# Orders of their own for the first and last groups of a pipelined kernel, and matmuls without a result ahead of TensorE's waits

## Chip, cores and metric

One Trainium2 chip, one core. The metric is the device time of one execution in microseconds (us), median of the runs.

## What is computed

Two layers of an audio tower over x of shape (128, 125, 128): 128 sequences, 125 steps, 128 channels. Cut to what matters:

```python
h = cosine_conv(x, taps=9)            # A: 117 steps x 64 features; dot / norm, times a sigmoid gate
h = h + B(ln(h))                      # B: causal linear attention without softmax, 8 heads
#   qs = s Q_h; Omega = tril(qs s^T); r = sum_h Omega (s E_h^T)
h = h + C(ln(h))                      # C: shared MLP + top 2 of 4 experts
h = h + D(ln(h))                      # D: softmax attention in windows of 64, 8 heads of 8
out = h + F(ln(h))                    # E: top 2 of 16 experts (64-128-64), F: layernorm of its result, gamma, beta
```

`cosine_conv` convolves with a 9x128x64 kernel and divides by the norm of the patch. All of it is in float32.

## The kernel before

The 128 sequences are worked on in NG = 32 groups of G = 4 sequences (N = 468 columns). Each group goes through the stages A (convolution), B, C, D, E (experts) and F (norm and store). Each stage is cut into steps, such as `B.omega.2`: stage, step, and its index within the group (one per sequence for B and D, one per pair of experts for E).

Everything is written by hand per engine, with semaphores between the engines. The order of work of each engine is a table, `ORDER` (L81): one iteration of a software pipeline, each step with a lag in groups. `B.omega.0+2` means that iteration `it` does this step for group `it - 2`. `run` (L368) writes iterations 0 to 8 out (those steps whose group exists), then a hardware loop of 23 iterations, then eight iterations more. So in the first and last groups an engine meets the loop's order with holes in it. I call the iterations written out ahead of the loop the fill, and those behind it the drain.

Names that matter here:
- A on TensorE (PE): `load` (L470) turns x in, `power` (L476) sums the norms and waits for VectorE's `x_lo` (L997), `conv` (L485) is 15 matmuls, `out` (L494) turns the result back. ScalarE (ACT) makes `x_hi` (L766).
- B: `feat` turns normed values (L502), `query` (L536) two steps, then for each of four sequences `omega` (L546, masked by VectorE at L1063) and `zed` (L553, copied by ScalarE at L839). `r` (L561), `out` (L568). An omega step waits for the copy of the zed step before it, a zed step for the mask: all use the same two PSUM banks.
- C: `feat`, `gate` (L584), `rows` (L611), `h1` (L595), `hs`, `h2`, `h2s`, `mlp` (L637), `out` (L568). SyncE spreads the weights over partitions by DMA through HBM (L407, L418).
- D: `feat`, `qk` (L645), `v` (L653), then for four sequences `score` (L664, L665), `flip` (L672), `mix` (L682), then `project` (L693) and `out` (L568). GpSimd (POOL) makes `k_head` (L1225).
- E: `feat`, `gate` (L703), `rows` (L611), `in` (L711, one per pair of experts, scaled by VectorE at L1171, relu by ScalarE at L941), `out` (L726), `fold` (L733).
- `late_weights`: work on weights that is done once. On ScalarE L753 and L755, on VectorE L973 to L985; `run` puts it behind iteration 1 on both.
- `e_in[1]` and `bc[0]` are PSUM banks: the second of E's in-matmuls, and the first of B's and C's.

The steps of TensorE that matter most:

```python
def omega_step(n, b):
    if b == 0:
        pe.wait_ge(q_made, n(2))
    else:
        pe.wait_ge(om_masked, n(4, b))
        pe.wait_ge(z_made, n(4, b))
```

Of the kernel before, what the change touches and what calls it, by code (L numbers as in the profile page):

```python
# [24 lines left out]
B, LX, CIN, TAPS, F = 128, 125, 128, 9, 64  # L25
L = LX - TAPS + 1
G = 4
NG = B // G
# [40 lines left out]
N_FIRST = PLAIN_AT["q0"][0]  # L69
# [39 lines left out]
}  # L109

STAGES = 1 + max(int(word.split("+")[1]) for words in ORDER.values() for word in words.split())


def schedule(name, it):
# [34 lines left out]
def tower(nc, x, split_w, plain_w, exact_w, last_w, out):  # L149
    with ExitStack() as ctx:  # L150
# [21 lines left out]
        def pl(name, a=0, n=None, rows=slice(0, 128)):  # L172
            at, w = PLAIN_AT[name]
            return plain[rows, at + a:at + a + (n or w)]
# [193 lines left out]
        def run(eng, name, steps, late=None):  # L368


            def iteration(it):
                known = {}
                for stage, step, k, lag in schedule(name, it):
                    steps[stage + "." + step](Group(eng, it, lag, known), k)

            for t in range(STAGES):
                iteration(t)
                if t == 1 and late:
                    late()
            with eng.Fori(STAGES, NG) as it:  # L380
                iteration(it)
            for t in range(NG, NG + STAGES - 1):
                iteration(t)

        block = ctx.enter_context(nc.Block())

# [68 lines left out]
        def _(pe):  # L455
            mm = nc.tensor.matmul
            turn = nc.tensor.transpose
            ident = pl("ident")
            pe.wait_ge(first_loaded, 16)
            pe.wait_ge(conv_split, 1)  # L460

# [9 lines left out]
                last.then_inc(x_turned, 1)  # L471

            def power(n, k):
                pe.wait_ge(x_lo_made, n())
                pe.wait_ge(sq_summed, n())
                mm(p_conv[tok, 508:512], pl("band", rows=slice(0, LX)), sq_sum[0:LX, :], start=True,  # L476
                   stop=True).then_inc(energy_sum, 1)
# [59 lines left out]
                last.then_inc(q_psum, 1)  # L537

            def omega_step(n, b):
                if b == 0:  # L540
                    pe.wait_ge(q_made, n(2))
                else:
                    pe.wait_ge(om_masked, n(4, b))
                    pe.wait_ge(z_made, n(4, b))
                for par, rows in enumerate(halves):
                    last = mm(bc[par][tok, 0:NP0 * L], feats["B"][rows, b * L:(b + 1) * L],  # L546
                              queries[rows, b * NP0 * L:(b + 1) * NP0 * L], start=True, stop=True)
                last.then_inc(om_psum, 1)

            def zed_step(n, b):  # L550
                pe.wait_ge(om_masked, n(4, b + 1))
                for par, rows in enumerate(halves):
                    last = mm(bc[0][rows, 0:NP0 * L], normed["B"][tok, b * F:(b + 1) * F],  # L553
                              omega[tok, par * NP0 * L:(par + 1) * NP0 * L], start=True, stop=True)
                last.then_inc(z_psum, 1)
# [7 lines left out]
                last.then_inc(res_psum["B"], 1)  # L563

            def turn_result(n, s, to):
                pe.wait_ge(res_made[s], n())
                for j in range(2):
                    last = turn(to[tok, j * 128:(j + 1) * 128], result[s][:, j * L:(j + 1) * L], ident)  # L568
                last.then_inc(res_turned[s], 1)
# [135 lines left out]
                last.then_inc(lg_psum["E"], 1)  # L705

            def expert_in(n, j):
                pe.wait_ge(e_relu, n(NPAIR, j))
                pe.wait_ge(e_scaled, n(NPAIR, j + 1))
                for i, rows in enumerate(halves):  # L710
                    last = mm(e_in[i][:, 0:N], pl("w1e", j * 128, 128, rows), scaled[j % 4][rows, :], start=True, stop=True)  # L711
                last.then_inc(e_psum, 1)
# [629 lines left out]
```

## Time and profile before

| | us |
|---|---|
| median of 3 runs | 1825.63 (1823.22 to 1828.27) |
| the profiled execution: its own time | 1827.41 |
| the profiled execution: its span | 1825.5 |
| TensorE busy | 1736.3 (95%) |
| weight loads (beside TensorE's matmuls) | 884.1 (48%) |
| VectorE busy | 1246.3 (68%) |
| ScalarE busy | 1001.0 (55%) |
| GpSimd busy | 415.3 (23%) |
| mean granted clock of TensorE | 0.968 |

The page is of one execution. Times in it count from the span's start; L numbers are lines of the kernel before. A line of the timeline gives start, duration, engine, line, operation, what it writes and reads, how many instructions are merged, and in brackets how long the engine was idle before it and what released it. A float32 matmul shows as two instructions, so x4 is two matmuls. Durations of pipelined matmuls overlap, so a step's length is read from its merged row.

### The profile page before, as it was taken

The numbers are of one execution on the slowest core, as the hardware profiler recorded it, in microseconds if no ns is written. First come the engines' busy times: TensorE is split into PE (matmuls) and PEld (weight loads), VectorE is DVE, ScalarE is ACT, GpSimd is POOL, SyncE is SP. The second block draws the span as 40 slices with busy tenths as digits, with TensorE's granted clock in tenths as the row PEclk, the third lists the DMA queues.
The fourth block names the chain that finished last, engine by engine and source line by source line (L and its number), as shares of the span: only waits on it lengthen the run. The fifth ranks groups of instructions, "written<-read, shape, count | busy, mean of one in ns | idle before, by whom it ended". The sixth has DMA issues, their size and how long they took to land. (4 is left out here: it accounts for less than half of the span.)

```text
span 1825.5 us, 40868 instructions
## 1 busy us (share of the span) xinstructions
PE 1736.3 (95%) x13344; PEld 884.1 (48%) x13344; DVE 1246.3 (68%) x3335; ACT 1001.0 (55%) x1956; POOL 415.3 (23%) x431
## 2 busy tenths in 40 slices
PE   5678899999999999999999999999999999999886
PEld 3234445555555455555554555555555555544431
DVE  3236677777777777777777777777777777776652
ACT  2134465565655655565556556555565665555542
POOL 1001122222212122222221222212222222122221
PEclk7569999999999999999999999999999999999997
DMA  2000221222222212222222121222211212222222
GB/s 96 6 17 18 61 62 37 49 53 52 62 62 62 56 37 53 45 58 62 62 62 49 40 58 41 62 62 62 62 44 41 62 41 62 58 58 58 59 47 52
DMA packets 82253, 95.54 MB, mean 52 GB/s; under 512 B 23952, under 2 KB 81680, under 8 KB 82064
## 3 DMA queue, kind: packets, MB, share of 16 engines
q1 hardware_dynamic: 82192, 94.76, 23.0%
q8 instruction: 34, 0.56, 0.1%
q14 instruction: 27, 0.22, 0.0%
HBM read 89.70 MB, written 5.03 MB: 52 GB/s over the span
## 5 line engine op out<-in xcount | busy, mean ns | idle before, releaser
L711 PE MATMUL p_in<-scaled,plain 64*128 64x468 f32 x1024 | 275.4, 593 | 6.6 <-ACT hid_e L941 5.0
L941 ACT ACTIVATE hid_e<-p_in 128x936 f32<-128x936 f32 x256 | 242.2, 946 | 57.8 <-PE p_in L711 52.8
L726 PE MATMUL p_out<-hid_e,plain 128*64 128x468 f32 x1024 | 251.7, 571 | 0.1
L1171 DVE TENSOR_TENSOR scaled<-featsE,w_allE 128x468 f32<-128x468 f32 x256 | 176.2, 710 | 83.1 <-ACT featsE L825 69.6
L1063 DVE TENSOR_TENSOR omega<-p_bc,plain 117x936 f32<-117x936 f32 x128 | 144.8, 1131 | 128.1 <-PE p_bc L546 127.7
L1214 POOL TENSOR_TENSOR norm<-energy,half 117x4 f32<-117x4 f32 x32 | 32.3, 1009 | 825.1 <-DVE energy L1003 825.1
L546 PE MATMUL p_bc<-queries,featsB 64*117 64x468 f32 x512 | 142.1, 616 | 7.7 <-ACT zed L839 6.3
L553 PE MATMUL p_bc<-omega,normedB 117*64 117x468 f32 x512 | 133.3, 600 | 13.2 <-DVE omega L1063 13.0
L1225 POOL TENSOR_TENSOR k_head<-k_win,plain 128x512 f32<-128x512 f32 x128 | 129.8, 1046 | 68.4 <-ACT k_win L904 68.4
L664 PE MATMUL p_win<-k_head,q_bd 128*128 128x512 f32 x256 | 138.5, 623 | 0.1
L839 ACT ACTIVATE zed<-p_bc 128x468 f32<-128x468 f32 x128 | 72.1, 564 | 111.2 <-PE p_bc L553 111.0
L1150 DVE TENSOR_REDUCE neg_max<-p_win 128x8 f32<-128x512 f32 x128 | 87.7, 685 | 49.6 <-PE p_win L665 49.6
L726 PEld LDWEIGHTS p_out<-hid_e,plain 128*64 128x64 f32 x1024 | 62.7, 136 | 110.2 <-issue 107.0
L878 ACT ACTIVATE hid<-p_bc,plain 128x468 f32<-128x468 f32 x128 | 76.4, 648 | 72.3 <-PE p_bc L595 72.3
L711 PEld LDWEIGHTS p_in<-scaled,plain 64*128 64x128 f32 x1024 | 92.8, 187 | 38.2 <-ACT hid_e L941 15.3
L665 PE MATMUL p_win<-exact 128*128 128x512 f32 x128 | 102.2, 798 | 0.0
L1153 DVE TENSOR_TENSOR shifted<-p_win,neg_max 128x512 f32<-128x512 f32 x128 | 88.6, 692 | 9.6
L1158 DVE RECIPROCAL inv_sum<-p_win 128x64 f32<-128x64 f32 x128 | 70.5, 551 | 31.0 <-PE p_win L682 30.5
L672 PEld LDWEIGHTS p_win<-plain,shifted 128*128 128x128 f32 x512 | 58.8, 140 | 56.3 <-issue 49.7
L935 ACT ACTIVATE probs_t<-p_win 128x512 f32<-128x512 f32 x128 | 76.1, 594 | 13.8 <-PE p_win L672 11.1
L672 PE MATMUL p_win<-plain,shifted 128*128 128x128 f32 x512 | 80.2, 279 | 0.0
L795 ACT ACTIVATE featsB<-p_bc 64x468 f32<-64x468 f32 x32 | 17.8, 555 | 113.1 <-PE p_bc L502 113.1
(207 smaller groups left out, 3348.6 us busy)
## 6 DMA issues: line engine op xcount, KB each, us to landing
w_allE<-w_dramE SPq DMA_DIRECT2D x128, 468.0 KB, 6.5
w_allC<-w_dramC SPq DMA_DIRECT2D x128, 117.0 KB
x_in<-x_dram SPq DMA_DIRECT2D x32, 250.0 KB
out_dram<-y_out SPq DMA_DIRECT2D x32, 117.0 KB
plain<-plain_dram SPq DMA_DIRECT2D x1, 2175.0 KB, 10.3
w_dramE<-w_rowsE SPq DMA_DIRECT2D x32, 29.2 KB, 1.8
w_biasE<-w_dramE SPq DMA_DIRECT2D x32, 29.2 KB, 8.6
h_all<-last_dram SPq DMA_DIRECT2D x1, 520.0 KB, 11.3
```

The source lines that it names most:

```text
L546: last = mm(bc[par][tok, 0:NP0 * L], feats["B"][rows, b * L:(b + 1) * L], queries[rows, b * NP0 * L:(b + 1) * NP0 * L], start=True, stop=True)
L553: last = mm(bc[0][rows, 0:NP0 * L], normed["B"][tok, b * F:(b + 1) * F], omega[tok, par * NP0 * L:(par + 1) * NP0 * L], start=True, stop=True)
L664: mm(win[0], q_bd[:, b * 128:(b + 1) * 128], k_head[:, b * 512:(b + 1) * 512], start=True, stop=False)
L665: mm(win[0], ex("query"), ex("rel"), start=False, stop=True).then_inc(s_psum, 1)
L672: last = turn(win[1][:, p * 128:(p + 1) * 128], shifted[:, p * 128:(p + 1) * 128], ident)
L711: last = mm(e_in[i][:, 0:N], pl("w1e", j * 128, 128, rows), scaled[j % 4][rows, :], start=True, stop=True)
L726: last = mm(p_out[rows, 0:N], pl("w2e", e * F, F), hid_e[j % 2][:, i * N:(i + 1) * N], start=(j == 0), stop=(j == NPAIR - 1))
L941: fn(hid_e[j % 2][:, :].rearrange("p (i n) -> p i n", i=2), p_in[:, :].rearrange("p (i c) -> p i c", i=2)[:, :, 0:N], ACT.Relu).then_inc(e ...
L1063: v.tensor_tensor(omega[tok, :].rearrange("u (q p t) -> u q p t", q=2, p=NP0), p_bc[tok, :].rearrange("u (q c) -> u q c", q=2)[:, :, 0:N]. ...
L1153: v.tensor_tensor(shifted[:, :].rearrange("q (h k) -> q h k", h=NH1), by_head, neg_max[:, :].unsqueeze(2).to_broadcast([128, NH1, WS]), AL ...
L1171: v.tensor_tensor(scaled[j % 4][:, :], feats["E"][:, :], w_all["E"][:, j * N:(j + 1) * N], ALU.mult)\
L1225: last = g.tensor_tensor(k_head[:, b * 512:(b + 1) * 512].rearrange("f (h k) -> f h k", h=NH1), k_win[:, b * WS:(b + 1) * WS].unsqueeze(1) ...
```

## The change

The tables `FILL` and `DRAIN` are new: for each engine they list the steps ahead of the loop and behind it, one by one, each with its group (`@0` is group 0, `@-1` the last). They hold the same steps as before. `late` in a table places `late_weights`. The loop and its table `ORDER` stay as they are.

TensorE gets `warm`: matmuls of the identity with the constants, whose result is never read, ahead of a step's waits. It is called in `power` (groups 0 and 1, two each, 429 columns), `omega_step` and `zed_step` (groups 0 and 1, one each), `turn_result` (B: groups 0 and 1, C and D: group 0) and `expert_in` (last group, 216 columns): 24 in the fill, 8 in the drain.

```diff
+FILL = {
...
+    "pe": (
+        "A.load.0@0 A.power.0@0 A.conv.0@0 A.out.0@0 A.load.0@1 A.power.0@1 B.feat.0@0 A.conv.0@1 B.query.0@0 "
...
+DRAIN = {
...
-            for t in range(STAGES):
-                iteration(t)
-                if t == 1 and late:
-                    late()
+            def listed(words, base):
+                for word in words.split():
+                    if word == "late":
+                        late()
+                        continue
+                    word, g = word.split("@")
+                    stage, step, k = word.split(".")
+                    steps[stage + "." + step](Group(eng, base + int(g), 0, {}), int(k))
+
+            listed(FILL[name], 0)
             with eng.Fori(STAGES, NG) as it:
                 iteration(it)
-            for t in range(NG, NG + STAGES - 1):
-                iteration(t)
+            listed(DRAIN[name], NG)
...
+            def warm(n, groups, to, times=1, width=N_FIRST):
+
+                if isinstance(n.index, int) and n.index in groups:
+                    for _ in range(times):
+                        mm(to[:, 0:width], ident, plain[:, 0:width], start=True, stop=True)
+
...
             def power(n, k):
+                warm(n, (0, 1), e_in[1], 2)
                 pe.wait_ge(x_lo_made, n())
...
             def omega_step(n, b):
+                warm(n, (0, 1), e_in[1])
...
             def zed_step(n, b):
+                warm(n, (0, 1), e_in[1])
...
             def turn_result(n, s, to):
+                warm(n, (0, 1) if s == "B" else (0,), e_in[1])
...
             def expert_in(n, j):
+                warm(n, (NG - 1,), bc[0], 1, 216)
```

Where rows move, first on TensorE at the end of B of group 0. Before (L546 and L553 are omega and zed, L561 r, L568 out, L470 and L476 load and power of group 2, L485 conv):

```order
L546 MATMUL p_bc<-queries,featsB 117x468 x2
L553 MATMUL p_bc<-omega,normedB 64x468 x2
L561 MATMUL p_bc<-zed,plain 64x234 x8
L568 MATMUL p_bc<-plain,resultB 117x128 x2
L470 MATMUL p_conv<-plain,x_in 128x125 x4
L476 MATMUL p_conv<-sq_sum,plain 117x4
```

Now (L761 and L769 are omega and zed, L683 load, L670 the matmul without a result, L690 power, L777 r, L785 out, L716 the features of group 1):

```order
L761 MATMUL p_bc<-queries,featsB 117x468 x2
L683 MATMUL p_conv<-plain,x_in 128x125 x4
L670 MATMUL p_in<-plain 128x429
L769 MATMUL p_bc<-omega,normedB 64x468 x2
L690 MATMUL p_conv<-sq_sum,plain 117x4
L777 MATMUL p_bc<-zed,plain 64x234 x8
L670 MATMUL p_in<-plain 128x429
L785 MATMUL p_bc<-plain,resultB 117x128 x2
L716 MATMUL p_bc<-plain,normedB 64x117 x4
```

Load and power of group 2 stand ahead of r of group 0, and its conv comes behind the features of group 1.

On VectorE, the late weights before (L1035 centers B of group 0, L973 to L985 are the late weights, L1046 is B's variance):

```order
L1035 SCALAR_TENSOR_TENSOR centeredB<-totalB,h_all 117x256
L973 TENSOR_TENSOR exact<-h_all,exact 64x512
L980 TENSOR_TENSOR plain<-plain,h_all 128x1040
L983 TENSOR_REDUCE w_sum<-plain 128x17
L985 SCALAR_TENSOR_TENSOR plain<-w_sum,plain 128x1088
L1046 TENSOR_REDUCE varB<-squaresB 117x4
```

Now (L1281 is the last of the four omega masks of group 0, L1191 to L1203 are the late weights, L1215 makes x_lo of group 2, L1221 reads its energy):

```order
L1281 TENSOR_TENSOR omega<-p_bc,plain 117x936
L1191 TENSOR_TENSOR exact<-h_all,exact 64x512
L1198 TENSOR_TENSOR plain<-plain,h_all 128x1040
L1201 TENSOR_REDUCE w_sum<-plain 128x17
L1203 SCALAR_TENSOR_TENSOR plain<-w_sum,plain 128x1088
L1215 TENSOR_TENSOR x_lo<-p_conv,x_hi 128x500
L1221 TENSOR_SCALAR energy<-p_conv 117x4
```

They have moved from between B's center and variance of group 0 to behind the masks of group 0, ahead of x_lo of group 2.

On TensorE in the drain, around D's features of the last group (before: L502 features, L645 qk, L703 E's gate, L653 D's v, L711 and L726 E's in and out of an earlier group):

```order
L502 MATMUL p_win<-plain,normedD 64x117 x4
L711 MATMUL p_in<-scaled,plain 128x468 x2
L645 MATMUL p_win<-featsD,plain 128x468 x2
L726 MATMUL p_out<-hid_e,plain 64x468 x4
L502 MATMUL p_conv<-plain,normedE 64x117 x4
L703 MATMUL p_conv<-plain,feats_gate 117x16 x4
L711 MATMUL p_in<-scaled,plain 128x468 x2
L726 MATMUL p_out<-hid_e,plain 64x468 x2
L653 MATMUL p_win<-plain,featsD 117x64 x4
```

Now (L716 features, L862 qk, L920 gate, L870 v, L929 and L944 in and out):

```order
L716 MATMUL p_win<-plain,normedD 64x117 x4
L944 MATMUL p_out<-hid_e,plain 64x468 x2
L929 MATMUL p_in<-scaled,plain 128x468 x2
L862 MATMUL p_win<-featsD,plain 128x468 x2
L716 MATMUL p_conv<-plain,normedE 64x117 x4
L929 MATMUL p_in<-scaled,plain 128x468 x2
L920 MATMUL p_conv<-plain,feats_gate 117x16 x4
L870 MATMUL p_win<-plain,featsD 117x64 x4
```

Between features and the step that needs them there is an E step more, and D's v comes directly behind E's gate.

## Rows read from the trace of the kernel before

**Rows 1.** Busy time by stretches: TensorE (PE), other engines, PEclk the granted clock.
```profile
25.00:125.00 100.00, 70.41 (x229) 29.50 (x228) 32.40 (x79) 23.30 (x44) 6.04 (x6) 0.60 0.04 11
125.00:200.00 75.00, 61.55 (x437) 32.25 (x436) 43.43 (x112) 33.84 (x72) 15.08 (x15) 0.96 0.06 15
200.00:1600.00 1400.00, 1398.12 (x11169) 726.36 (x11167) 1032.79 (x2779) 829.56 (x1629) 342.16 (x345) 1.00 0.25 55
...
1675.00:1770.00 95.00, 83.52 (x770) 39.43 (x767) 61.26 (x158) 48.13 (x91) 24.69 (x25) 1.00 0.29 66
1770.00:1818.00 48.00, 37.22 (x145) 11.87 (x143) 15.16 (x37) 15.40 (x22) 4.98 (x5) 0.82 0.24 47
```

**Rows 2.** TensorE's timeline, B of group 0: start, duration, instruction, idle before.
```profile
30.47 0.57 PE L502 MATMUL p_bc<-plain,normedB 117*64 117x117 f32 x4 [2.71 <-issue]
32.40 1.68 PE L536 MATMUL p_bc<-featsB,plain 64*128 64x468 f32 x4 [1.36 <-ACT featsB L796]
...
43.85 1.91 PE L546 MATMUL p_bc<-queries,featsB 64*117 64x468 f32 x4 [0.76 <-ACT zed L839]
46.99 1.82 PE L553 MATMUL p_bc<-omega,normedB 117*64 117x468 f32 x4 [1.23 <-DVE omega L1063]
...
60.91 3.39 PE L561 MATMUL p_bc<-zed,plain 128*64 128x234 f32 x16 [0.66 <-ACT zed L839]
```

**Rows 3.** TensorE's timeline, from the end of B of group 0.
```profile
65.34 1.04 PE L470 MATMUL p_conv<-plain,x_in 125*128 125x125 f32 x4
67.77 0.56 PE L476 MATMUL p_conv<-sq_sum,plain 125*117 125x4 f32 x2 [1.39 <-DVE x_lo L997]
...
74.22 0.56 PE L502 MATMUL p_bc<-plain,normedB 117*64 117x117 f32 x4
76.15 1.06 PE L536 MATMUL p_bc<-featsB,plain 64*128 64x468 f32 x4 [1.36 <-ACT featsB L796]
...
80.36 1.83 PE L546 MATMUL p_bc<-queries,featsB 64*117 64x468 f32 x4 [0.70 <-ACT queries L831]
```

**Rows 4.** TensorE's timeline, B of group 2.
```profile
140.01 1.05 PE L546 MATMUL p_bc<-queries,featsB 64*117 64x468 f32 x4 [0.76 <-ACT zed L839]
142.29 1.01 PE L553 MATMUL p_bc<-omega,normedB 117*64 117x468 f32 x4 [1.23 <-DVE omega L1063]
...
152.90 1.80 PE L561 MATMUL p_bc<-zed,plain 128*64 128x234 f32 x16 [0.66 <-ACT zed L839]
```

**Rows 5.** VectorE's timeline around the late weights.
```profile
23.25 0.43 DVE L1035 SCALAR_TENSOR_TENSOR centeredB<-totalB,h_all 117x256 f32<-117x256 f32 x1
...
26.95 1.29 DVE L985 SCALAR_TENSOR_TENSOR plain<-w_sum,plain 128x1088 f32<-128x1088 f32 x1
28.40 0.42 DVE L1046 TENSOR_REDUCE varB<-squaresB 117x4 f32<-117x260 f32 x1 [0.16 <-issue]
```

**Rows 6.** TensorE's waits, 1675 to 1770 us: sum, times, longest.
```profile
PE p_win L645 <- ACT featsD L796: 1.7, 2, 1.0
PE p_conv L611 <- DVE weightE L1136: 1.7, 2, 0.8
PE p_conv L703 <- ACT feats_gate L814: 1.6, 2, 0.8
PE p_win L653 <- ACT q_bd L904: 1.5, 2, 0.7
```

**Rows 7.** TensorE's timeline, two successive 512-column matmuls of D.
```profile
1760.57 1.12 PE L664 MATMUL p_win<-k_head,q_bd 128*128 128x512 f32 x2
1761.13 0.79 PE L665 MATMUL p_win<-exact 128*128 128x512 f32 x1
```

**Rows 8.** TensorE's timeline, D's last turn and E of the last group.
```profile
1769.38 0.48 PE L568 MATMUL p_win<-plain,resultD 128*117 128x128 f32 x2
...
1797.49 1.93 PE L711 MATMUL p_in<-scaled,plain 64*128 64x468 f32 x4 [1.04 <-ACT hid_e L941]
...
1810.41 1.06 PE L711 MATMUL p_in<-scaled,plain 64*128 64x468 f32 x4
```

More of the change, by code:

```diff
@@ L111 @@
 STAGES = 1 + max(int(word.split("+")[1]) for words in ORDER.values() for word in words.split())
+FILL = {
[40 rows of a table added]
+    "act": (
[28 rows of a table added]
+    "dve": (
[31 rows of a table added]
+    "pool": (
[5 rows of a table added]
+}
+DRAIN = {
[36 rows of a table added]
+    "act": (
[21 rows of a table added]
+    "dve": (
[23 rows of a table added]
+    "pool": (
[4 rows of a table added]
+}
 def schedule(name, it):
```

186 rows, old and new, of tables (DRAIN, FILL) are left out of this document.

## Prediction

> **What bounds the kernel now.** I read the busy time by stretches first [rows 1]. From 200 to 1600 us TensorE is busy 1398.12 of 1400 us at full clock, so in the loop TensorE's own work is the time, and the loop's order isn't touched. What is left lies at the two ends. From 25 to 125 us TensorE is busy 70.41 of 100 us and its granted clock is 0.60; from 125 to 200 us it is busy 61.55 of 75; from 1675 to 1770, 83.52 of 95; from 1770 to 1818, 37.22 of 48 at 0.82. Since the loop behind the fill is saturated, each microsecond by which the fill ends earlier moves the end as well.
>
> The granted clock has two levels, 1.2 and 2.4 GHz. A mean of 0.60 means the low level for about 80% of the stretch, and half of 0.8 x 70.4 us, about **28 us**, is what the low level costs there. The timeline of TensorE shows it by instruction. In B of group 0 an omega step takes 1.91 us and a zed step 1.82 [rows 2], in B of group 2, at full clock, 1.05 and 1.01 [rows 4]; the r step 3.39 against 1.80. The waits between them are the same at both levels: 1.23 us for VectorE's mask, 0.75 for ScalarE's copy. So at the low level one omega-zed pair repeats every 5.72 us (1.91 + 1.23 + 1.82 + 0.76), at the full one every 4.04 (1.05 + 1.23 + 1.01 + 0.75). In B of group 0 the low level goes with TensorE at work 65% of the time; in B of group 2 the same waits stand between steps, some with D's matmuls in them, and the clock stayed full.
>
> The waits of the drain come last [rows 6, 8].
>
> **The change part by part.** The steps are the same; only the order at the ends and 32 matmuls are new.
>
> *Matmuls without a result.* There are 24 in the fill: 4 ahead of power, 8 ahead of omega, 8 ahead of zed, 4 ahead of turned results. Each has 429 columns. The nearest row is the 512-column matmul of L664, whose successor starts 0.56 us later [rows 7]; 429/512 of that is 0.47 us at full clock, and about 0.94 at the low level as an upper end. They stand in waits of 1.23, 0.75 and 1.39 us, so at full clock nearly all are covered and at the low level they overrun the 0.75 waits by some 0.2. Where another step fills the same wait already (C.gate in B of group 1), 0.47 comes on top. Cost: between 0 and 22.6 us (24 x 0.94, nothing hidden); I take **1.0**, near the lower end, since the rows show the waits.
>
> *What they bring.* With them TensorE works through almost the whole 5.7 us of a pair at the low level (1.91 + 1.82 and two of 0.8 to 0.94), and the dense runs of convolutions in this trace ended at the full level each time: the B features behind them take 0.57 and 0.56 us, and the queries of group 1 behind those 1.06 against 1.68 [rows 2, 3]. I take the full level from B's queries of group 0 on. Group 0: omega 4 x 0.86, zed 4 x 0.81, queries and a turn 1.9, together 8.6. Group 1: the same 6.7, the r step 1.6, C's features, gate and a turn 1.3, together 9.6. The other 10 of the 28 us lie in convolutions and in C of group 0, where few or no such matmuls stand: 1.5 of it. Minus 1.0 for a fall of the clock behind the stall named below. Sum **18.7**, bounds 0 and 28.
> The Trainium skill (TensorE: Matmul & The Clock Gate, Part 1) says that the ramp costs a typical kernel under 1% of its span. By that at most 18 us were to be had here and the whole sum would be about 0.5 us smaller; the 28 us of this trace are 1.5% and speak against taking the rule as a cap.
>
> *Orders of the fill.*
> - VectorE's late weights stood ahead of B's variance of group 0: the centering ends at 23.7, the variance starts at 28.40 [rows 5]. They are moved behind the fourth omega mask, and B's center and variance are ahead of the second x_lo. B's features can then start near 24 us instead of 30.47, and the convolution of group 1 (15 matmuls, 3.3 us at full, 5.9 at low clock) lies between features and queries, in the 1.36 us wait for ScalarE's copies. I put the first query at 29.5 against 32.40 [rows 2]: **2.9**, bounds 0 and 6.
> - Turn and power of group 2 lie inside B's last waits; before, the turn (1.04 us from 65.34), the 1.39 us wait and power (until 68.3) stood alone behind it [rows 3], with the wait for its result behind them: **3.1**, less if they delay B.
> - The wait between B's features and its query, 1.36 us [rows 3], is filled by the convolution for groups 1 and 2: **2.7**.
> - From 125 to 200 us TensorE idles 13.5 us [rows 1]. Many small swaps fill it there (D.v and A.out between B's steps, E.feat ahead of zed). I take **3.0**, bounds 0 and 7.
> - The price: the late weights now stand ahead of x_lo of group 2, and TensorE's power of group 2 waits for that, with the r step of group 0 and all behind it queued. From the end of the last mask to r it was 0.1 + zed 1.01 + wait 0.66, about 1.8 at full clock; now it is the late block, 23.7 to 28.24 and so 4.5 [rows 5], then x_lo 0.7 and power 0.5: 5.7. **Minus 3.9**, bounds 0 and 4.5. TensorE is idle for some 4 us there, so I let the r step of group 0 and the convolution behind it stay at the low level (counted above). SP's queue has only one swap (the load of group 4 ahead of C's first spread): its 0.3 us issue stands ahead of a store that waits for ScalarE's rows. Taken as 0; the shorter C stage behind it is the cover, and if it fails, C's second product is late by about 1 us.
>
> *Orders of the drain.* TensorE idles 11.5 us from 1675 to 1770 [rows 1]; 1.7 wait for D's features, 1.7 for E's weights, 1.6 for E's gate features, 1.5 for D's queries [rows 6]. The new order puts an E matmul into each of these waits. What counts is only how much earlier D's last result is turned (1769.38, [rows 8]), since the chain behind it (E's features, top, spread, eight pairs, fold, store) is the same and takes until the end. Covered: about half of the 6.5 us, 3.2, and one pair of E matmuls (0.98) which now comes after that turn; together 4.2, with D's own chain of scores through VectorE as the next limit, which is why I take no more. The 8 matmuls of 216 columns ahead of E.in of the last group cost 0.24 each at full clock (216/512 of 0.56). There an in-step (1.06) waits 1.04 only where no out-step stands between, and later not at all [rows 8], so six are uncovered: 1.4. They may end the low level at 1797 sooner, where an in-step takes 1.93 against 1.06 [rows 8]: plus 1.2. Drain: **4.0**, bounds 0 and 8.
>
> *Sum.* 18.7 + 2.9 + 3.1 + 2.7 + 3.0 - 3.9 - 1.0 = 25.5 for the fill, 4.0 for the drain: **29.5 us**. Against the profiled execution's 1827.4 that gives 1797.9; the median of the runs shown is 1.8 lower, so 1796.
>
> **Rivals.**
> 1. *The clock holds throughout and the stall is hidden.* For: power of group 2 may find x_lo done if B runs slower than I think. Then 3.9 comes back, the r step and one convolution run at full clock (3.6), and the drain gives 7.5: 40.5 in all, **1785**. Against: [rows 5] show 4.5 us in one block. 0.14.
> 2. *The clock swings.* The waits are filled only in part, and at 74 and 76 us the features and queries of group 1 ran full, but the omega step at 80.36 ran low again [rows 3]. If B gets the full level half of the time, 9.3 of the 18.7 go: gain 20, **1806**. The Trainium skill (the same page, the section on a second failure mode with PSUM queues) describes this: many micro-idles between groups of matmuls make the clock swing between its levels. The rows of B of group 2 at full clock speak against it [rows 4]. 0.15.
> 3. *The clock stays low.* Only the order pays: 29.5 - 18.7 and 1 more for the overrun: 9.8, **1816**. 0.08.
> 4. *The steps are moved but TensorE's end isn't.* A wait of C or D (POOL's k_head, C's spread through HBM) takes over in the fill and the drain is bound by D's chain: **1825**. [Rows 1] speak against it, since TensorE's backlog is saturated from 200 us on. 0.04.
> 5. *Slower: the new matmuls delay what they stand in front of, and the clock doesn't rise.* If none of the 24 is hidden, 22.6 at the low level, and 1.9 for the eight of the last group; against 11.8 from the orders (11.7 - 3.9 + 4.0): 12.7 slower, **1838**. It decides when less than about half of their time lies in waits. For: they are issued unconditionally, ready or not. Against: every wait of B is as long as one of them [rows 2, 4]. 0.03.
>
> **How the numbers follow.** The forecast has 0.56, the rivals 0.14, 0.15, 0.08, 0.04, 0.03. The predicted time is the forecast's, 1796. The range 1784 to 1812 holds the forecast with its bounds and rivals 1 and 2 (0.85 together). A difference of 0.3% (5.5 us) is about what a measurement of this kernel tells from none. Faster by more: forecast and rivals 1 to 3, 0.93; within: 0.04; slower: 0.03.
>
> **What would show it.** In the profile after: granted clock between 30 and 100 us near 0.9 with B's omega steps at 1.05 us; B's first query at 29 to 30 us; an idle gap of about 4 us on TensorE ahead of power of group 2, released by VectorE's x_lo; the window in which TensorE is first saturated 25 us earlier; the last turn of D 4 to 5 us closer to the last saturated window. The prediction is wrong if omega steps stay at 1.9 us, if the loop shows TensorE idle, or if the waits ahead of B's steps grow beyond 1.23 and 0.75.

## The result

The changed kernel takes 1811.97 us (median of four runs, 1811.15 to 1812.20); the kernel before, on the same chip, 1824.43 (four runs, 1821.80 to 1828.27). The ratio is 0.9915, 95% interval 0.9896 to 0.9934: 0.85% faster, outside the 0.3% that a measurement can tell from nothing. That is 12.5 us by the medians and 15.2 us between the two profiled executions (1827.41 before, 1812.20 after; spans 1825.5 and 1810.3). The forecast was 1796, a gain of 29.5. The time lies 0.03 us inside the slow end of its range, 1784 to 1812; runs of one kernel differ by more than that, so this side of the edge is luck. The direction held, and the forecast gain was more than twice the real one.

### The profile page after: what moved, and what is told of

The parts are those of the page before. It is cut to its first block and busy times, and to the rows that moved or that the text cites. A ratio compares the mean times of both kernels' runs of the same rounds, so it can differ in the third digit from the quotient of the medians.

```text
span 1810.3 us, 40996 instructions
## 1 busy us (share of the span) xinstructions
PE 1744.4 (96%) x13408; PEld 884.2 (49%) x13408; DVE 1247.6 (69%) x3335; ACT 999.2 (55%) x1956; POOL 416.3 (23%) x431
## 5 line engine op out<-in xcount | busy, mean ns | idle before, releaser
L929 PE MATMUL p_in<-scaled,plain 64*128 64x468 f32 x1024 | 273.6, 592 | 4.3 <-ACT hid_e L1159 2.3
L944 PE MATMUL p_out<-hid_e,plain 128*64 128x468 f32 x1024 | 251.7, 570 | 0.0
L1281 DVE TENSOR_TENSOR omega<-p_bc,plain 117x936 f32<-117x936 f32 x128 | 144.8, 1131 | 121.7 <-PE p_bc L761 121.3
L761 PE MATMUL p_bc<-queries,featsB 64*117 64x468 f32 x512 | 136.0, 592 | 4.2 <-ACT zed L1057 2.7
L769 PE MATMUL p_bc<-omega,normedB 117*64 117x468 f32 x512 | 127.0, 574 | 5.4 <-DVE omega L1281 5.2
L929 PEld LDWEIGHTS p_in<-scaled,plain 64*128 64x128 f32 x1024 | 92.5, 187 | 44.5 <-issue 22.7
L944 PEld LDWEIGHTS p_out<-hid_e,plain 128*64 128x64 f32 x1024 | 61.4, 136 | 107.3 <-issue 102.1
L1153 ACT ACTIVATE probs_t<-p_win 128x512 f32<-128x512 f32 x128 | 75.9, 593 | 26.8 <-PE p_win L889 24.4
L812 PE MATMUL p_bc<-featsC,plain 64*128 64x468 f32 x256 | 67.5, 602 | 2.2 <-ACT hid L1096 1.0
```

Of the source, the lines that this page charges most:

```text
L944: last = mm(p_out[rows, 0:N], pl("w2e", e * F, F), hid_e[j % 2][:, i * N:(i + 1) * N], start=(j == 0), stop=(j == NPAIR - 1))
L1281: v.tensor_tensor(omega[tok, :].rearrange("u (q p t) -> u q p t", q=2, p=NP0), p_bc[tok, :].rearrange("u (q c) -> u q c", q=2)[:, :, 0:N]. ...
```

## The profile after

Busy time by stretches of the kernel after, with the same columns as [rows 1] (busy us and instructions of PE, PEld, DVE, ACT, POOL; granted clock, DMA share, GB/s):

```profile
0.00:25.00 25.00, 13.67 (x46) 9.20 (x47) 7.74 (x20) 7.00 (x12) 5.25 (x18) 0.93 0.51 176
25.00:125.00 100.00, 82.30 (x341) 36.02 (x342) 40.87 (x93) 33.38 (x66) 11.30 (x12) 0.90 0.04 11
125.00:200.00 75.00, 66.75 (x561) 33.59 (x560) 50.22 (x145) 35.13 (x74) 10.43 (x11) 0.95 0.17 42
200.00:1600.00 1400.00, 1398.00 (x11057) 724.03 (x11057) 1027.25 (x2763) 826.64 (x1626) 345.43 (x347) 1.00 0.24 54
...
1675.00:1770.00 95.00, 81.92 (x648) 36.72 (x646) 57.80 (x159) 44.87 (x86) 22.29 (x22) 0.97 0.23 51
```

Against [rows 1]: the clock from 25 to 125 us rose from 0.60 to 0.90, TensorE's busy time there from 70.41 to 82.30 us, and the loop is saturated as before, 1398.00 of 1400.

TensorE's timeline in B of group 0 (start, duration, instruction, idle before it; L670 is the matmul without a result, L761 omega, L769 zed, L777 r):

```profile
27.76 1.05 PE L750 MATMUL p_bc<-featsB,plain 64*128 64x468 f32 x4
...
36.27 1.05 PE L761 MATMUL p_bc<-queries,featsB 64*117 64x468 f32 x4
37.24 0.99 PE L670 MATMUL p_in<-plain 128*128 128x429 f32 x2
38.55 1.01 PE L769 MATMUL p_bc<-omega,normedB 117*64 117x468 f32 x4 [0.32 <-DVE omega L1281]
39.49 0.99 PE L670 MATMUL p_in<-plain 128*128 128x429 f32 x2
40.41 1.05 PE L761 MATMUL p_bc<-queries,featsB 64*117 64x468 f32 x4
...
46.82 1.01 PE L769 MATMUL p_bc<-omega,normedB 117*64 117x468 f32 x4
52.16 0.56 PE L690 MATMUL p_conv<-sq_sum,plain 125*117 125x4 f32 x2 [4.33 <-DVE x_lo L1215]
52.64 3.39 PE L777 MATMUL p_bc<-zed,plain 128*64 128x234 f32 x16
55.96 1.80 PE L670 MATMUL p_in<-plain 128*128 128x429 f32 x2
```

Omega and zed run at the full level (1.05 and 1.01 us, where [rows 2] had 1.91 and 1.82), and a pair repeats every 40.41 - 36.27 = 4.14 us, against 5.72 before. The two matmuls of a pair take 0.92 each (39.49 to 40.41) and fill the old waits of 1.23 and 0.75 us but for 0.32: inside B they are nearly free, 0.1 us a pair beyond the 4.04 of full clock. Then comes the stall the prediction named, 4.33 us, and behind it r at the low level, 3.39, and the matmul of the result's turn, 1.80.

Why VectorE's x_lo was late, from its own timeline:

```profile
45.63 1.13 DVE L1281 TENSOR_TENSOR omega<-p_bc,plain 117x936 f32<-117x936 f32 x1 [1.15 <-PE p_bc L761]
46.80 0.69 DVE L1191 TENSOR_TENSOR exact<-h_all,exact 64x512 fp32r<-64x512 f32 x1
...
50.04 1.29 DVE L1203 SCALAR_TENSOR_TENSOR plain<-w_sum,plain 128x1088 f32<-128x1088 f32 x1
51.42 0.68 DVE L1215 TENSOR_TENSOR x_lo<-p_conv,x_hi 128x500 fp32r<-128x500 f32 x1
```

The late weights stand in one block of 4.6 us (46.80 to 51.42) between the last mask and x_lo; VectorE is busy throughout, TensorE waits for it.

The drain, TensorE's timeline of the kernel after at D's last turn and in the last group (rows that answer to [rows 8]):

```profile
1753.95 0.48 PE L785 MATMUL p_win<-plain,resultD 128*117 128x128 f32 x2 [0.55 <-ACT resultD L1066]
...
1786.81 0.63 PE L670 MATMUL p_bc<-plain 128*128 128x216 f32 x2
1787.37 1.06 PE L929 MATMUL p_in<-scaled,plain 64*128 64x468 f32 x4
...
1789.29 0.63 PE L670 MATMUL p_bc<-plain 128*128 128x216 f32 x2
1789.86 1.05 PE L929 MATMUL p_in<-scaled,plain 64*128 64x468 f32 x4
```

D's last turn is 56.35 us from the end of the span, 56.1 before (1825.5 - 1769.38): no closer, where 4 to 5 us were forecast. In the last group a pair of expert steps repeats every 2.49 us with the new matmul in it.

**How much each end gave.** B's r step of the same group, well inside the loop, tells what the fill gave. Before, and after:

```profile
462.42 1.80 PE L561 MATMUL p_bc<-zed,plain 128*64 128x234 f32 x16
```

```profile
445.84 1.80 PE L777 MATMUL p_bc<-zed,plain 128*64 128x234 f32 x16
```

The fill gave 462.42 - 445.84 = 16.6 us (forecast 25.5), and the drain 15.2 - 16.6 = -1.4 (forecast +4.0). This is by one profiled execution of each kernel. Earlier milestones mislead: the r step of group 3 stood 22 us earlier than before, that of group 6 only 16. Nothing was lost between them; the new order runs B's steps ahead of E's and D's work, which is caught up later. Only where the loop is saturated does a distance count. Below this distance is called the lead at 450 us.

**The lead, added up.** TensorE's idle time of the first 200 us fell from 56.5 to 37.3 us (13.41 + 29.59 + 13.45, and 11.33 + 17.70 + 8.25). What the low level cost is estimated by the missing clock (1 minus the granted one) times the busy time of each stretch: 28.2 + 2.5 + 1.4 = 32.1 us before and 8.2 + 3.3 + 1.0 = 12.5 after. The 24 new matmuls took 24 x 0.92 = 22.1 at the full level. Together 19.2 + 19.6 - 22.1 = 16.7, against 16.6 measured. The clock thus gave back 19.6, orders and matmuls together (the next experiment parts them), and the price is 22.1 us of new work, of which the waits took less than the forecast had.

## Experiments

The experiments are three sets, each with the kernel before on the same chip: the first four, to late_early; half_width, old_drain, sp_drain and sp_fill; and the other four. The second and third ran on another chip than the first. The median of the kernel before was 1827.67 us in the first two sets (11 and 7 runs) and 1829.37 in the third (9 runs). So late_early and what stands on it are compared by the ratio to the kernel before, with its 95% interval behind it.

### Orders and matmuls apart

Only the orders, the five calls of `warm` removed:

```diff
-                warm(n, (0, 1), e_in[1], 2)
-                warm(n, (0, 1), e_in[1])
-                warm(n, (0, 1), e_in[1])
-                warm(n, (0, 1) if s == "B" else (0,), e_in[1])
-                warm(n, (NG - 1,), bc[0], 1, 216)
```

> The changed kernel without any of the 32 matmuls without a result: the new orders alone. My prediction's sums (theory P): the fill's orders bring 11.7 - 3.9 = 7.8 us and the drain's 4.2, so about 12 us under the kernel before, 1812 to 1813. Theory L (a ledger of TensorE's time up to the loop: only idle time and time at the low clock that is gone can shorten it): in the changed kernel idle and result-less work together are 59 us up to 200 us against 56 us idle before, so the orders bring next to nothing in the fill and the drain is 1 to 2 us longer: 1821 to 1828, the low clock between 25 and 125 us back at 0.60 to 0.70.

Measured: 1819.41 us, ratio 0.996 [0.994, 0.998]; lead at 450 us 462.42 - 455.60 = 6.8. The clock stayed low, as two rows of its profile show (stretches with the columns above; TensorE's timeline):

```profile
25.00:125.00 100.00, 72.00 (x263) 32.56 (x263) 36.67 (x87) 28.62 (x54) 7.48 (x8) 0.68 0.03 11
```

```profile
45.40 1.91 PE L759 MATMUL p_bc<-queries,featsB 64*117 64x468 f32 x4 [0.75 <-ACT zed L1052]
48.53 1.82 PE L766 MATMUL p_bc<-omega,normedB 117*64 117x468 f32 x4 [1.22 <-DVE omega L1276]
51.11 1.91 PE L759 MATMUL p_bc<-queries,featsB 64*117 64x468 f32 x4 [0.75 <-ACT zed L1052]
...
59.58 0.55 PE L689 MATMUL p_conv<-sq_sum,plain 125*117 125x4 f32 x2 [3.51 <-DVE x_lo L1210]
```

The orders of the fill alone are worth 6.8, close to the 7.8 forecast (11.7 - 3.9), stall included. The forecast summed waits and work moved away, though. TensorE's idle time up to 200 us fell by only 4.2 (56.5 to 52.3), and the low level by 4.7 (32.1 to 27.4, by the estimate above), so the nearness is in part luck. The 1819.41 lies between what the two theories gave, 1812 to 1813 and 1821 to 1828.

Only the matmuls, the old order at both ends:

```diff
-            listed(FILL[name], 0)
+            for t in range(STAGES):
+                iteration(t)
+                if t == 1 and late:
+                    late()
...
-            listed(DRAIN[name], NG)
+            for t in range(NG, NG + STAGES - 1):
+                iteration(t)
```

> The orders of before at both ends, with all 32 matmuls without a result. Theory P: 18.7 of clock minus 1.0: about 17 us faster, 1807 to 1808. Theory L: the clock is what brings the gain; some 20 us of low level go, and what isn't covered of 24 x 0.91 us comes on top, so 10 to 15 us faster, 1810 to 1815, and the granted clock from 25 to 125 us at 0.85 or more. If the clock rises only with both (rival), it stays near 0.65 and the kernel is no faster than 1820.

Measured: 1816.31 us, 0.9933 [0.9911, 0.9956]; the runs spread from 1813.64 to 1824.99, and the profiled one was the slowest of them, so its lead of 4.1 us understates the case. Clock 0.82 from 25 to 125 us and 0.89 from 125 to 200: high for part of the fill, not for all of it. It is slower than both theories had it, but faster than the rival's 1820. The two halves alone are 8.3 and 11.4 us faster than the kernel before. Their sum of 19.6 is more than the 15.4 of both in the fill (fill_only, below). That an order which fills a wait leaves less for the matmuls to fill would explain it; the difference of 4.2 us is about as large as the intervals, so this isn't shown.

Both in the fill, nothing in the drain:

```diff
-                warm(n, (NG - 1,), bc[0], 1, 216)
...
-            listed(DRAIN[name], NG)
+            for t in range(NG, NG + STAGES - 1):
+                iteration(t)
```

> The changed kernel with the drain as before (its order, and no matmul ahead of E.in). If the drain's part costs 1 to 2 us, as the offset of equal steps between the two traces says (16.8 us in the loop, 15.2 at the end), this is 1 to 3 us faster than the changed kernel: 1809 to 1811, offset at the end 16 to 17. Theory P (the drain brings 4.0): 4 us slower, 1816.

Measured: 1812.24 us, 0.9924 [0.9897, 0.9951], the same as the whole change (0.9915): the drain's part is worth nothing that can be measured. Neither the 4.0 of the prediction nor the 1 to 3 us of cost expected here shows. Against orders_only the lead grows from 6.8 to 15.9 us. The two kernels have the same order in the fill, so the clock and the gain that goes with it come from the matmuls.

### The stall

The late weights on VectorE moved to behind power of group 1, beside TensorE's convolution for that group:

```diff
-        "A.low.0@1 B.scale.0@0 A.power.0@1 A.fold.0@1 B.omega.0@0 B.omega.1@0 A.gate.0@1 A.load.0@2 B.omega.2@0 "
-        "A.out.0@1 B.center.0@1 B.omega.3@0 late A.low.0@2 A.power.0@2 B.var.0@1 B.scale.0@1 B.out.0@0 "
+        "A.low.0@1 B.scale.0@0 A.power.0@1 late A.fold.0@1 B.omega.0@0 B.omega.1@0 A.gate.0@1 A.load.0@2 B.omega.2@0 "
+        "A.out.0@1 B.center.0@1 B.omega.3@0 A.low.0@2 A.power.0@2 B.var.0@1 B.scale.0@1 B.out.0@0 "
```

> The changed kernel with VectorE's late weights moved from behind the fourth omega mask of group 0 to behind power of group 1, where VectorE has some 3.5 us free under the convolution. Theory S (the stall is paid in full): the 4.33 us gap ahead of TensorE's power of group 2 and the low level behind it (r 3.39 instead of 1.80, the turn and the convolution behind) go, 6 to 8 us: 1804 to 1806. Rival (absorbed: B of group 1 then waits for something else): less than 2 us, 1810 to 1812.

Measured: 1805.60 us (1802.51 to 1808.56), 0.9885 [0.9855, 0.9914]; lead 462.42 - 439.52 = 22.9, 6.3 more than the change. TensorE's timeline where the stall was:

```profile
46.66 1.01 PE L769 MATMUL p_bc<-omega,normedB 117*64 117x468 f32 x4
47.59 0.37 PE L690 MATMUL p_conv<-sq_sum,plain 125*117 125x4 f32 x2
48.32 1.80 PE L777 MATMUL p_bc<-zed,plain 128*64 128x234 f32 x16 [0.37 <-ACT zed L1057]
50.06 0.99 PE L670 MATMUL p_in<-plain 128*128 128x429 f32 x2
```

The block now runs on VectorE from 24.03 to 28.56 us, while TensorE convolves. The wait of 4.33 is gone, and r and what follows run at full level: r starts 4.3 us earlier and takes 1.80 rather than 3.39, the next matmul 0.99 rather than 1.80: 4.3 + 1.6 + 0.8 = 6.7 us up to the result's turn, of which 6.3 arrive in the loop. A stall of 4.3 us cost 6.3, since the clock fell behind it. By the runs of this set it is 6.6 us less than fill_only, with no overlap of their ranges, as theory S said. From 25 to 125 us the granted clock is 0.97.

### What the matmuls cost and hold

All from here on stand on late_early. Half the width in the fill:

```diff
-                warm(n, (0, 1), e_in[1], 2)
+                warm(n, (0, 1), e_in[1], 2, 216)
...
-                warm(n, (0, 1), e_in[1])
+                warm(n, (0, 1), e_in[1], 1, 216)
```

(and so in zed and in the result's turn)

> late_early with the 24 matmuls without a result of the fill at 216 columns instead of 429 (some 0.46 us instead of 0.91 each at full clock). Theory W (their time up to loop entry is paid where it overruns a wait, and half of it keeps the clock as well): the granted clock from 25 to 125 us stays above 0.9 and the kernel is 1 to 4 us faster than late_early's 1805.6. Rival (the clock needs them in full): the clock falls in B of group 0 or 1 to 0.6 to 0.8 and it is 4 to 12 us slower, 1810 to 1817.

Measured: 1808.33 us (1804.52 to 1809.35), 0.9883 [0.9855, 0.991], against late_early's 0.9885: no difference, and neither theory's time. The granted clock is lower, 0.90 where late_early had 0.97 from 25 to 125 us, and 0.91 for 0.95 behind it:

```profile
25.00:125.00 100.00, 82.27 (x371) 39.76 (x372) 44.98 (x105) 35.11 (x69) 12.14 (x12) 0.90 0.04 11
125.00:200.00 75.00, 67.11 (x555) 34.94 (x552) 48.91 (x139) 35.32 (x75) 11.07 (x12) 0.91 0.21 48
```

The lead is 20.7, 2.3 less than late_early's. But it wasn't B that lost the clock, as the rival had it: omega steps of both groups still take 1.05 us, and a pair repeats every 4.03 us, 0.11 sooner than with the full width. B's first query comes at 29.31 rather than 27.60, since the convolution ahead of it rose to the full level later, and C's second product of group 0 takes 3.39 us rather than 1.79. The latter says little about the width. In old_drain (below), whose fill is that of late_early to the word, the same product also took 3.39 and the clock from 25 to 125 us was 0.93; in two more kernels with this fill (sp_drain, tail_three) it took 1.79.

The four in the result's turn removed, then one of power's two as well:

```diff
-                warm(n, (0, 1) if s == "B" else (0,), e_in[1])
```

> late_early without the four matmuls without a result ahead of turned results (B of groups 0 and 1, C and D of group 0), each 0.9 us (1.8 at the low level) in front of a wait of 0.47 to 0.6. Theory O (what overruns its wait is paid): 0.4 to 0.5 each at full clock, 1.3 where the clock is low, together 2 to 3 us less: 1803. Rival (they keep the clock up into the C stage and the next convolution): the clock from 25 to 125 us falls below 0.93 and it is no faster, 1806 to 1810.

```diff
-                warm(n, (0, 1), e_in[1], 2)
+                warm(n, (0, 1), e_in[1], 1)
...
-                warm(n, (0, 1) if s == "B" else (0,), e_in[1])
```

> trim_turn with one matmul without a result ahead of power of groups 0 and 1 instead of two. The two take 2.9 us at the low level from 8.9 us on, against 2.4 us from the turn to power in the kernel before. Theory O: the first power comes 0.4 us earlier, the second up to 1.2: 1 to 1.5 us less than trim_turn, 1802. Rival: the clock rises later in the first convolution and that eats it, same as trim_turn.

Measured: 1807.60 us, 0.9881 [0.9857, 0.9905], and 1808.14, 0.9884 [0.9862, 0.9907]. Neither is faster than late_early, as the rivals said. The clock from 25 to 125 us is 0.91 and 0.89; the lead is 24.0 and 21.4, but trim_fill's profiled execution was the slowest of its five (1811.08). Where trim_fill lost is plain from its timeline: with one matmul ahead of power instead of two the granted clock of the first 25 us is 0.87 rather than 0.93, and B's first query comes at 29.78 rather than 27.34 us. So in these two executions the second matmul more than returned what it overruns its wait by; the medians, 0.5 us apart, don't show it. In trim_turn C's second product of group 0 ran low, as in old_drain:

```profile
86.25 3.39 PE L836 MATMUL p_bc<-hid,plain 128*64 128x468 f32 x8 [0.57 <-ACT hid_s L1101]
```

### The drain

The old order of the drain, the new matmuls of the last group removed:

```diff
-            listed(DRAIN[name], NG)
+            for t in range(NG, NG + STAGES - 1):
+                iteration(t)
...
-                warm(n, (NG - 1,), bc[0], 1, 216)
```

> late_early with the drain of before (order and no matmuls ahead of E.in). By the offsets of equal steps (r of the last groups: 16.8 falls to 13.3 with the drain's new order, stays at 16.1 with the old one) the end comes 1 to 2 us earlier: 1803.5 to 1805; if the drain's new order and its matmuls pay (prediction: 4.0), 1809.

Measured: 1805.57 us, 0.9877 [0.9851, 0.9902], against late_early's 0.9885: no difference. Between the r step and the last fold but one, late_early loses 22.9 - 20.9 = 2.0 us of its lead, old_drain none (22.5 and 22.6). That would be the price of the new tables of the drain, but it isn't the same in all kernels that have them: the changed kernel loses 2.6, trim_fill 3.6, and orders_only and sp_fill lose nothing (each gains 0.2). Nor is the last group's time. From fold to fold it takes 25.4 us before, 24.2 in the changed kernel and late_early, 24.9 in old_drain, 24.4 in orders_only without its matmuls, and 26.8 to 26.9 in half_width and trim_fill with the same matmuls as late_early: there its first two in-steps ran at the low level (1.9 us), in late_early at the full one (1.06). So what the drain's tables and the last group's matmuls are worth isn't shown; neither comparison shows a gain, where +4.0 was forecast.

In the profile after, one possible cost shows. SyncE's queue (issues, start and duration), after:

```profile
1701.45 0.30 SPq L613 DMA_DIRECT2D w_dramC<-w_rowsC  x1
1704.82 3.05 SPq L624 DMA_DIRECT2D w_allC<-w_dramC  x4
1707.91 0.48 SPq L628 DMA_DIRECT2D w_biasC<-w_dramC  x1
```

and before:

```profile
1715.66 0.31 SPq L407 DMA_DIRECT2D w_dramC<-w_rowsC  x1
1717.00 2.39 SPq L418 DMA_DIRECT2D w_allC<-w_dramC  x4
```

The spread of C's last weights follows their store by 3.37 us after, by 1.34 before. In the new table E's spread of the last group but two is issued whole ahead of C's, and the store lies behind its four transfers of 468 KB each; before, two of them came behind C's. VectorE then waits for it, D's mix is queued behind, and TensorE waits 1.81 us for that (VectorE's and TensorE's timelines, after):

```profile
1710.27 0.65 DVE L1361 TENSOR_TENSOR hid<-hid,w_allC 128x468 f32<-128x468 f32 x1 [1.35 <-DMA w_biasC<-w_dramC]
1710.83 0.55 DVE L1376 RECIPROCAL inv_sum<-p_win 128x64 f32<-128x64 f32 x1
1711.46 0.23 DVE L1380 TENSOR_TENSOR mixed<-p_win,inv_sum 128x64 f32<-128x64 f32 x1
```

```profile
1711.83 0.63 PE L889 MATMUL p_win<-plain,shifted 128*128 128x128 f32 x4 [1.81 <-DVE mixed L1380]
```

Orders_only and sp_fill have this wait too (1.40 and 1.35 us) and lose nothing, so it can't be the whole of it.

If it is a part of the cost, SyncE's queue in the order of before should return it:

```diff
-        "E.spread.0@-6 E.spread.1@-6 F.store.0@-8 C.spread.0@-4 E.keep.0@-5 E.spread.0@-5 E.spread.1@-5 "
...
+        "E.spread.0@-6 C.spread.0@-4 F.store.0@-8 E.spread.1@-6 E.keep.0@-5 E.spread.0@-5 C.spread.0@-3 F.store.0@-7
...
```

> late_early with SyncE's drain table in the order of before (C's spread ahead of E's second spread), all other tables of the drain new. Theory Q (the 1.81 us wait of TensorE at L889 comes from VectorE behind C's product, which waits for C's spread behind E's): that wait goes below 0.5 us, and the end is 1 to 2 us earlier than late_early, about 1804. Rival (the new orders of VectorE and TensorE are what costs): no change, 1805 to 1806, and the wait stays.

Measured: 1812.08 us (1810.69 to 1814.59), 0.991 [0.9883, 0.9938]: 6.5 us slower than late_early, which no theory had. VectorE's and TensorE's timelines of this kernel tell why:

```profile
1666.87 0.65 DVE L1385 TENSOR_TENSOR scaled<-featsE,w_allE 128x468 f32<-128x468 f32 x1 [8.62 <-DMA w_allE<-w_dramE]
1667.44 1.20 DVE L1357 TENSOR_TENSOR hid<-hid,w_allC 128x468 f32<-128x468 f32 x2
```

```profile
1668.78 1.04 PE L850 MATMUL p_bc<-w_biasC,plain 4*64 4x234 f32 x4 [6.22 <-DVE hid L1357]
```

VectorE's new table has E's multiplications ahead of C's second product, so it waits 8.62 us for E's second spread, which SyncE now issues behind C's (at 1659.74 us), and TensorE waits 6.22. The tables of the engines fit each other; this one can't be put back alone. C's last spread does follow its store by 1.34 us again, so the order of SyncE's queue had held it back. What that was worth stays open.

The one swap in SyncE's fill, C's first spread ahead of the load of group 4:

```diff
-        "A.load.0@0 A.load.0@1 A.load.0@2 A.load.0@3 A.load.0@4 C.spread.0@0 C.spread.0@1 A.load.0@5 E.keep.0@0 "
+        "A.load.0@0 A.load.0@1 A.load.0@2 A.load.0@3 C.spread.0@0 A.load.0@4 C.spread.0@1 A.load.0@5 E.keep.0@0 "
```

> late_early with SyncE's spread of C of group 0 ahead of the load of group 4. In late_early TensorE waits 2.48 us for C's second product behind that spread (rows ready at 77.5, stored at 81.1 behind the load). Theory Q: the wait falls to about 0.8 and the end comes 1.5 to 2 us earlier, 1803.5 to 1804. Rival (the load of group 4 is late instead and A of group 4 waits, or the transfers' own time decides): no change.

Measured: 1806.34 us, 0.9878 [0.985, 0.9905]: no change against 0.9885. C's weights did come sooner. Late_early, TensorE's timeline:

```profile
86.64 1.79 PE L837 MATMUL p_bc<-hid,plain 128*64 128x468 f32 x8 [0.57 <-ACT hid_s L1102]
...
92.33 1.04 PE L854 MATMUL p_bc<-w_biasC,plain 4*64 4x234 f32 x4 [2.48 <-DVE hid L1361]
...
95.84 1.80 PE L670 MATMUL p_in<-plain 128*128 128x429 f32 x2
```

and with the swap:

```profile
87.59 3.29 PE L837 MATMUL p_bc<-hid,plain 128*64 128x468 f32 x8 [0.57 <-ACT hid_s L1102]
...
93.06 0.61 PE L854 MATMUL p_bc<-w_biasC,plain 4*64 4x234 f32 x4 [0.75 <-ACT hid L1113]
...
95.72 1.80 PE L670 MATMUL p_in<-plain 128*128 128x429 f32 x2
```

The wait of 2.48 us fell to 0.75, though the product ahead of it ran at the low level, 3.29 rather than 1.79. That product started 0.95 later, a delay that stood already at C's features (59.78 for 58.83) and so isn't the swap's, and C ended at 95.72 rather than 95.84. From that product on the swapped kernel is 1.07 us shorter, about the 1 us that the prediction named. By the r step of the loop it is 1.9 behind late_early: from 125 to 200 us its granted clock was 0.91, late_early's 0.95. Whether the swap has a part in that isn't shown.

### The best of it

Late_early with the old order of the drain, and the last group's matmul only ahead of its first three steps:

```diff
-            listed(DRAIN[name], NG)
+            for t in range(NG, NG + STAGES - 1):
+                iteration(t)
...
-                warm(n, (NG - 1,), bc[0], 1, 216)
+                if j < 3:
+                    warm(n, (NG - 1,), bc[0], 1, 216)
```

> late_early with the drain's order of before, and the matmul ahead of E.in of the last group only for the first three of eight. In the changed kernel the last pairs follow each other every 2.48 us against 2.10 before (0.37 each), and the first three in-steps come at the full level. Expected against old_drain: 0 to 1.5 us less; against late_early: 5 x 0.37 = 1.9 less; 1804. Rival: the low level doesn't end sooner with them, same as old_drain, 1805.6.

Measured: 1804.55 us (1801.39 to 1806.88), 0.9866 [0.9842, 0.989]. The time is the expected one, the reason isn't seen: its last group took 26.6 us from fold to fold, not 1.9 less than late_early's 24.2, as the second and third in-steps ran at the low level again.

The same with the trims of trim_fill and the swap of sp_fill:

> trim_fill, the drain of tail_three and C's spread of group 0 ahead of the load of group 4, together. If the parts add: 2.5 + 1.2 + 1.5 + 1 less than late_early, about 1799 to 1800. If the clock of the fill eats the trims: 1804 to 1808.

Measured: 1805.15 us, 0.9869 [0.9847, 0.9892]. The parts don't add up to 1799 or 1800. Tail_three has the lowest median, 1.3% below the kernel before; late_early and all versions on it but sp_drain can't be told from it. The one step beyond the change whose gain is shown is the place of the late weights.

## Why the prediction was about half right

**What held.** The loop stays saturated, and what the fill gains arrives at its end. The clock rises with the matmuls: granted 0.90 (about 0.9 was named) with omega at 1.05 us. The first query came at 27.76, sooner than the 29.5 forecast. The gap ahead of power of group 2 was 4.33 us for 3.9 forecast, released by x_lo. The orders of the fill alone gave 6.8 for 7.8 forecast, partly by luck: some half of it is clock, which the forecast didn't count there.

**The step that failed most: the cost of the matmuls without a result.** I priced one at 0.47 us, from the 0.56 between the starts of two 512-column matmuls [rows 7]. Those overlap; the first of them lasts 1.12. 429/512 of the duration is 0.94, and 0.92 was measured. At twice the price they no longer fit into the waits outside B's pairs: ahead of power two of them overrun a wait of 1.39 us. TensorE's timeline, after:

```profile
8.03 1.07 PE L683 MATMUL p_conv<-plain,x_in 125*128 125x125 f32 x4 [8.03 <-DMA x_in<-x_dram]
8.89 3.07 PE L670 MATMUL p_in<-plain 128*128 128x429 f32 x4
11.75 0.41 PE L690 MATMUL p_conv<-sq_sum,plain 125*117 125x4 f32 x2
```

11.75 - 8.89 = 2.86 us stand where 1.39 was waited, 1.5 too much, in each of two groups; in the turns they take 1.6 us at the low level, in front of waits of 0.47 to 0.56. Against orders_only, the matmuls' 22.1 us took away 52.3 - 37.3 = 15.0 of idle: 7.1 unhidden, where the term was 1.0. The clock's term was 18.7 for their effect; on top of the orders the low level fell by 27.4 - 12.5 = 14.9. So 14.9 - 7.1 = 7.8 by this sum, and 16.6 - 6.8 = 9.8 by the lead, stand for a forecast of 17.7. The sum is 0.1 us off the lead for the change and 2.1 for orders_only; for warm_only it misses it by 4.7, so the split between clock and cost isn't sharper than that. An overrun isn't a net loss in itself either: the second matmul ahead of power brought B's first query 2.4 us forward (trim_fill against trim_turn), and neither half the width nor fewer matmuls gained anything.

Of the 14.3 us that are missing from the forecast (29.5 - 15.2, by the profiled executions), the unhidden matmuls make 6.1, the clock 3.8, the orders of the fill 1.0 and the drain 5.4; together they are 2.0 too many, which is the error of the sum.

**The clock's term** was taken as if full level, once reached, held until C. The stall broke it (r 3.39), and C of group 0 ran low in after (3.39 for its second product; this isn't put down to the stall, as it also happens without it). That is rival 2 in part, but the time, 1812, lies beyond rival 2's 1806, since rival 2 kept the cost at 1.0. The Trainium skill (TensorE: Matmul & The Clock Gate, the section on a second failure mode with PSUM queues) has micro-idles between groups of matmuls make the clock swing between its levels, in another kernel. The trace agrees that it swings where the waits stay: in C of group 0, with waits of 0.57 to 1.38 us between its steps, the second product ran at the low level in after (3.39 us) and at the full one in late_early (1.79). That the waits are the cause, no run here shows for C.

**The stall's price** was 3.9 for the wait and 1.0 for the low level behind it; removing it gave 6.3. The convolution behind r, which I had let run low as well, ran at the full level.

**The drain** was forecast at +4.0 and gave -1.4 by the profiles and nothing by the medians (fill_only). The step that failed is that filling TensorE's waits would bring D's last turn 4 to 5 us closer to the end: it stands at 56.35 us for 56.1, and at 56.3 in orders_only. That D's mixes are queued on VectorE behind C's second product, whose weights come later through SyncE's queue, is argued from the timelines; the cause stays open. My statement that SyncE's queue has only one swap was wrong: the second part of E's spread moved ahead of C's spread as well, in both tables. The last group's matmuls were priced at 0.24 each and stretch a pair from 2.10 to 2.49 us, 0.39 each. In after the first in-steps ran at the full level and gave as much back; in half_width, with the same matmuls, they ran low.

## What to carry to other kernels

Filler matmuls can hold TensorE's clock through a fill that waits in small pieces, but each must be priced by the duration of a row of its kind, not by the distance to the next row, and laid against the wait it stands in. Where it fits it is nearly free; what overruns is paid, and whether the clock returns it has to be tried for each place. Count a fill's gain at a step inside the saturated loop, as idle time saved plus low-level time saved minus work added, never at milestones in the fill. Put one-off work on an engine into a stretch in which that engine waits, since a stall of 4.3 us on TensorE cost 6.3; and treat the orders of several queues as one table, because putting back one queue alone cost 6.5 us here.

## What was unexpected

- Less filler work was not less time. With half of it (216 columns), or 4 to 6 of 24 removed, the ratio stayed at 0.9881 to 0.9884, against 0.9885.
- The same product of C in the fill took 1.79 us in late_early and 3.39 in old_drain, two kernels with the same fill, and the last group took from 24.2 to 26.9 us in kernels with the same last group. So one profiled execution doesn't tell what a small change did to the clock behind it. Runs of one kernel spread by up to 6 us here (late_early 1802.51 to 1808.56) and by 11 in warm_only, and differences of 2 to 3 us between the last versions aren't shown.
